# A graph layer on one core: the mixing's offset is added by TensorE inside the edge stream instead of by GpSimd in the node loop

### What is the reference?

```python
xn = layernorm(x)                                   # x: 6250 x 256
x = x + gnn(xn, edges) + mix(xn)                    # both read xn
x = x + moe_ffn(layernorm(x))                       # 16 experts, two for each node

# gnn: feats = xn @ W (4 heads x 64); for each of 100,000 edges a score
#      leaky(self[src] + neigh[dst]) * weight, softmax over the edges of a src node,
#      sum of alpha * feats[dst] into src, bias, relu
# mix: k, v = instance norm of xn @ w_qkv; dots = k^T v per head (8 heads x 64)
#      out = (q @ dots / n) @ w_out + b_out
```

### What was edited?

The offset moves into the mixing in the stream. In the node loop `shift` goes, with the stores to `xb_d`; the last tile of X alone, which holds zeros past the last node, is stored once as `x_last_d`. In the stream X is read from the input `x`, the last tile from `x_last_d`. The offset is loaded as `bout`, the same row on all 128 partitions, and PE adds it as a first product of each group: identity times `bout`, repeated for the tiles of the group, with `start=True`, on which the products with G accumulate.

The mixing takes seven tiles in a step instead of five: steps 16 to 22 (`LAST = 22`), in groups of two, two, two and one. PE runs them behind slots 4, 10, 16 and 22, VectorE adds them ahead of slots 8, 14, 20 and 26. Transposed tiles lie in the last seven tiles of X all along, `xt_late` goes; in step 22 each group's tiles of X are loaded as soon as PE is done with the transposed tiles in their place (`xb_behind`), and `add_mix` waits for each of these loads. Steps 23 to 25 have no mixing. The room of `bout` in the stream is found by laying `max_f` over `z`.

```diff
-    bout = sb("bout", [P, D])                                  # in nodes_and_sort
...
+            sp.wait_ge(x_tail_in, 16)
+            sp.dma_start(m["x_last_d"], X[:, NT - 1, :]).then_inc(x_last_stored, 16)
             sp.wait_ge(wqT_copied, PAIRS)
             sp.dma_start(m["wqT_d"], wqT.rearrange("p g d -> p (g d)")).then_inc(wq_stored, 16)
-            def shifted_out(g):
-                tiles = tiles_of(g)
-                sp.wait_ge(x_shifted, tiles[-1] + 1)
-                sp.dma_start(m["xb_d"][tiles[0] * P:(tiles[-1] + 1) * P, :].rearrange("(t p) d -> p t d", p=P),
-                             X[:, tiles[0]:tiles[-1] + 1, :]).then_inc(xb_stored, 16)
...
-                for g in range(GROUPS):
-                    if i == min(tiles_of(g)[-1] + 1, NT - 1):
-                        shifted_out(g)
...
-            def shift(i):
-                pool.wait_ge(xn_made, i + 1)
-                nc.gpsimd.tensor_tensor(X[:, i, :], X[:, i, :], bout[:], ALU.add).then_inc(x_shifted, 1)
             normalise(0)
             normalise(1)
-            pool.wait_ge(w_in, 16 * (4 + H))
-            for i in range(NT):
-                if i + 2 < NT:
-                    normalise(i + 2)
-                shift(i)
+            for i in range(2, NT):
+                normalise(i)
...
-    DB, MB = 4, 5                                              # in edge_stream
+    DB, MB = 4, 7
     DOTS = -(-NT // DB)
-    MIX = NSB - -(-NT // MB)
+    MIX = DOTS + 3
+    LAST = MIX + NT // MB - 1
     LATE = NSB - 2
+    PARTS = -(-MB // 2)
...
-    max_f, max_b, top = sb("max_f", [HS, P]), sb("max_b", [HS, P]), sb("seg_top", [HS, P])
+    max_f, max_b, top = z[:].rearrange("p h s -> p (h s)"), sb("max_b", [HS, P]), sb("seg_top", [HS, P])
+    bout = sb("bout", [P, D])
...
             def xb(lo, hi):
-                sp.dma_start(X[:, lo:hi, :], m["xb_d"][lo * P:hi * P, :].rearrange("(t p) d -> p t d", p=P)).then_inc(xb_in, 16)
+                if lo == NT - 1:
+                    sp.dma_start(X[:, lo, :], m["x_last_d"]).then_inc(xb_in, 16)
+                else:
+                    sp.dma_start(X[:, lo:hi, :], a["x"][lo * P:hi * P, :].rearrange("(t p) d -> p t d", p=P)).then_inc(xb_in, 16)
...
             kv_batch(0, 0)
             kv_batch(1, 1)
+            sp.dma_start(bout[:], a["b_out"].rearrange("(u n) -> u n", u=1).to_broadcast([P, D])).then_inc(mix_w_in, 16)
             sp.wait_ge(flip_copied, 2)
...
-                elif stage == "mix" and there(k + 1):
-                    sp.wait_ge(mix_psum, (k - MIX + 1) * 3)
-                    if not isinstance(k, int) or k + 1 < LATE:
-                        xt(xt_early, (k - MIX + 1) * MB, MB)
-                    elif k + 1 == LATE:
-                        xb(NT - MB, NT)
-                        sp.wait_ge(half_looked, 2 * NSB)
-                        xt(xt_late[0], (k - MIX + 1) * MB, 4)
-                        xt(xt_late[1][:, 0:1, :], (k - MIX + 1) * MB + 4, 1)
-                    else:
-                        xt(xt_late[0], (k - MIX + 1) * MB, 4)
+                elif stage == "mix" and not (isinstance(k, int) and k >= LAST):
+                    sp.wait_ge(mix_psum, (k - MIX + 1) * PARTS)
+                    xt(xt_early, (k - MIX + 1) * MB, MB)
+                elif stage == "mix" and k == LAST:
+                    for c in range(1, PARTS):
+                        xb_behind(k, c)
...
+            def xb_behind(k, c):
+                at, n = groups(k)[c]
+                sp.wait_ge(mix_psum, (k - MIX) * PARTS + (c + 1))
+                xb(NT - MB + at, NT - MB + at + n)
...
             def mix(k, c):
                 at, n = groups(k)[c]
-                pe.wait_ge(mix_added, (k - MIX) * 3 + (c + 1))
+                pe.wait_ge(mix_added, (k - MIX) * PARTS + (c + 1))
...
+                nc.tensor.matmul(p_mix[:, 0:n * D].rearrange("p (t d) -> p t d", d=D), ident[:],
+                                 bout[:].unsqueeze(1).to_broadcast([P, n, D]), start=True, stop=False)
                 for i in range(at, at + n):
                     for b in range(KB):
-                        ins = nc.tensor.matmul(p_mix[:, (i - at) * D:(i - at + 1) * D], turned_tile(k, i)[:, b * P:(b + 1) * P], G[:, b, :],
-                                               start=(b == 0), stop=(b == KB - 1))
+                        ins = nc.tensor.matmul(p_mix[:, (i - at) * D:(i - at + 1) * D], xt_early[:, i, b * P:(b + 1) * P], G[:, b, :],
+                                               start=False, stop=(i == at + n - 1 and b == KB - 1))
...
-                    if s in (9, 12, 15) and (s - 9) // 3 < len(groups(k)):          # PE
-                        mix(k, (s - 9) // 3)
+                    if s % 6 == 4 and s // 6 < len(groups(k)):
+                        mix(k, s // 6)
...
-                if c == 0:                                                            # add_mix
-                    dve.wait_ge(xb_in, 16 * (4 if isinstance(k, int) and k >= LATE else 3))
-                dve.wait_ge(mix_psum, (k - MIX) * 3 + (c + 1))
+                dve.wait_ge(xb_in, 16 * (4 + c if isinstance(k, int) and k == LAST else 3))
+                dve.wait_ge(mix_psum, (k - MIX) * PARTS + (c + 1))
...
-                    if s in (12, 15, 18) and (s - 12) // 3 < len(groups(k)):        # DVE
-                        add_mix(k, (s - 12) // 3)
+                    if s % 6 == 2 and s > 2 and (s - 8) // 6 < len(groups(k)):
+                        add_mix(k, (s - 8) // 6)
```

More of the change, by code:

```diff
@@ L146, in nodes_and_sort @@
     kv_stored = [sem(f"kv_stored{i}") for i in range(KVB)]
-    x_shifted, xb_stored, wq_stored = sem("x_shifted"), sem("xb_stored"), sem("wq_stored")
+    x_last_stored, wq_stored = sem("x_last_stored"), sem("wq_stored")
     wq_turned, wqT_copied = sem("wq_turned"), sem("wqT_copied")
@@ L250, in _ @@
                              kv_sb[:, i % KVB, :]).then_inc(kv_stored[i % KVB], 16)
-                for g in range(GROUPS):
-                    if i == min(tiles_of(g)[-1] + 1, NT - 1):
-                        shifted_out(g)
             sp.wait_ge(wq_stored, 16)
-            sp.wait_ge(xb_stored, 16 * GROUPS)
+            sp.wait_ge(x_last_stored, 16)
             for par in range(2):
@@ L335, in _ @@
             act.dma_start(attn[:, 0, :], a["a_neigh"].rearrange("(u h) o -> u (h o)", u=1).to_broadcast([P, HF])).then_inc(w_in, 16)
-            act.dma_start(bout[:], a["b_out"].rearrange("(u n) -> u n", u=1).to_broadcast([P, D])).then_inc(w_in, 16)
             def spread(g):
@@ L412, in weights_prepared @@
             def weights_prepared():
-                dve.wait_ge(w_in, 16 * (4 + H))
+                dve.wait_ge(w_in, 16 * (3 + H))
                 for b in range(KB):
@@ L573, in _ @@
             pe.wait_ge(ident_made, 2)
-            pe.wait_ge(w_in, 16 * (4 + H))
+            pe.wait_ge(w_in, 16 * (3 + H))
             for g in range(PAIRS):
@@ L682, in edge_stream @@
     MH, GRP = INNER // 64, INNER // P
-    DB, MB = 4, 5
+    DB, MB = 4, 7
     DOTS = -(-NT // DB)
-    MIX = NSB - -(-NT // MB)
+    MIX = DOTS + 3
+    LAST = MIX + NT // MB - 1
     LATE = NSB - 2
-    assert DOTS == 13 and MIX == 16 and NT - DB * (DOTS - 1) == 1 and LATE % RB == 0
+    assert DOTS == 13 and NT % MB == 0 and NT - DB * (DOTS - 1) == 1 and MIX % RB == 0 and LAST % RB == 0 and LAST < LATE
+    PARTS = -(-MB // 2)
     def sb(name, shape, dt=F32):
@@ L742, in edge_stream @@
     xt_early = X[:, NT - MB:NT, :]
-    xt_late = [hot_t[:].bitcast(F32).rearrange("p (t d) -> p t d", d=D), spread.bitcast(F32).rearrange("p (t d) -> p t d", d=D)]
     lane_p = wide[3][:, 0:P]
@@ L816, in blocks @@
         written(DOTS // RB, MIX // RB, "between")
-        loop(MIX // RB, LATE // RB - 1, "mix", links)
-        written(LATE // RB - 1, TURNS, "mix")
+        loop(MIX // RB, LAST // RB, "mix", links)
+        written(LAST // RB, TURNS, "mix")
     def batch(k):
@@ L823, in groups @@
     def groups(k):
[L825 to L832, removed]
+        if isinstance(k, int) and k > LAST:
+            return []
+        return [(c, min(2, MB - c)) for c in range(0, MB, 2)]
     def there(k):
@@ L927, in step @@
                     rel_out(k + 2)
+                if isinstance(k, int) and k == LAST:
+                    xb_behind(k, 0)
                 if there(k + 3):
@@ L1094, in heads_out @@
                 if part == 0:
-                    pe.wait_ge(mix_w_in, 32)
+                    pe.wait_ge(mix_w_in, 48)
                     pe.wait_ge(dots_copied, 3)
@@ L1113, in mix @@
                 at, n = groups(k)[c]
-                pe.wait_ge(mix_added, (k - MIX) * 3 + (c + 1))
+                pe.wait_ge(mix_added, (k - MIX) * PARTS + (c + 1))
                 if c == 0:
-                    late = isinstance(k, int) and k >= LATE
-                    pe.wait_ge(xt_in, (k - MIX + 1) * 16 + (16 if late else 0))
+                    pe.wait_ge(xt_in, (k - MIX + 1) * 16)
                     pe.wait_ge(g_made, 1)
```

(12 more changed lines are left out.)

### What does the profiler show before the change?

The page is one execution under the profiler, slowest core; times in us unless marked ns, Lnnn a source line. Parts: engine busy times, 40 slices in busy tenths (PEclk is TensorE's granted clock), DMA queues, the critical chain, the costliest instruction groups (busy, mean ns, idle before and its releaser), DMA issues. The chain is left out here.

```text
span 2448.1 us, 39602 instructions
## 1 busy us (share of the span) xinstructions
PE 1659.2 (68%) x7927; PEld 1237.1 (51%) x7928; DVE 1729.4 (71%) x3925; ACT 1394.1 (57%) x4628; POOL 1365.7 (56%) x1295
## 2 busy tenths in 40 slices
PE   3798861116576677677776676765540999999965
PEld 1344431013354454455544454543540999999954
DVE  6988999985588778788766666667970444444468
ACT  2555543322687887878796868785430343444334
POOL 2544420006777777777777777760574566666521
PEclk9999985558677777777788989888555999999988
DMA  6333430014456555454655555542566333333454
GB/s 199 134 147 147 170 113 0 0 44 146 136 164 199 163 172 178 150 195 137 210 149 172 146 152 144 157 117 62 171 84 88 98 105 105 105 105 105 99 174 150
DMA packets 173332, 323.65 MB, mean 132 GB/s; under 512 B 34435, under 2 KB 108720, under 8 KB 173182
## 3 DMA queue, kind: packets, MB, share of 16 engines
q1 hardware_dynamic: 110750, 172.84, 22.0%
q0 software_dynamic: 54176, 140.57, 20.2%
q10 hardware_dynamic: 8256, 8.68, 2.1%
HBM read 248.04 MB, written 73.94 MB: 132 GB/s over the span
## 5 line engine op out<-in xcount | busy, mean ns | idle before, releaser
L953 POOL DMA_INDIRECT big<-feat_d,pair_idx x832 | 815.4, 980 | 281.2 <-issue 189.5
L980 ACT ACTIVATE big<-big 128x64 f32<-128x64 f32 x3328 | 800.4, 333 | 0.8
L1079 PE MATMUL wide<-big 128*128 128x260 f32 x1664 | 614.2, 488 | 203.0 <-DVE big L1380 164.4
L1380 DVE TENSOR_TENSOR big<-big,wide 128x260 f32 x832 | 350.8, 422 | 223.7 <-PE wide L1079 116.3
L1079 PEld LDWEIGHTS wide<-big 128*128 128x128 f32 x1664 | 325.9, 230 | 301.0 <-ACT big L980 169.4
L313 ACT ACTIVATE big<-big 128x896 f32<-128x896 f32 (+2 forms) x153 | 136.9, 895 | 173.4 <-DVE big L538 157.8
L2076 PEld LDWEIGHTS p_h<-xT,w_sb 128*128 128x128 f32 x1808 | 220.5, 193 | 5.7
L2076 PE MATMUL p_h<-xT,w_sb 128*128 128x128 f32 x1808 | 220.9, 276 | 0.0
L2087 PE MATMUL p_o<-w_sb,hT 128*128 128x256 f32 x904 | 213.9, 379 | 1.1 <-DVE w_sb L2025 1.1
L1966 POOL DMA_INDIRECT moe_d<-x_out,x_to x113 | 134.2, 1188 | 134.9 <-DVE x_idx L2005 95.1
L278 POOL TENSOR_SCALAR xn<-X,mean,rstd 128x256 f32<-128x256 f32 x49 | 99.4, 2029 | 184.2 <-PE p_t L616 146.5
(11 more groups left out here) (330 smaller groups left out, 2805.6 us busy)
## 6 DMA issues: line engine op xcount, KB each, us to landing
big<-code_d SPq DMA_DIRECT2D x52, 512.0 KB
kv_d<-big SPq DMA_DIRECT2D x49, 512.0 KB, 2.7
X<-kv_d SPq DMA_DIRECT2D x12, 2048.0 KB, 11.7
big<-in_L_ffn_w_dram SPq DMA_DIRECT2D x32, 512.0 KB, 10.6
b_sb<-in_L_ffn_b_dram SPq DMA_DIRECT2D x113, 128.0 KB, 3.0
big<-feat_d,pair_idx POOLq DMA_INDIRECT x832
big<-moe_d SPq DMA_DIRECT2D x7, 1792.0 KB, 9.9
feat_d<-feat_sb SPq DMA_DIRECT2D x49, 130.0 KB, 2.7
```

The source lines that it names most:

```text
L953: nc.gpsimd.indirect_dma_start(out=rows[:, n // SB % RB, n % SB, :], out_offset=None, in_=m["feat_d"], in_offset=bass.IndirectOffsetOnAxis ...
L980: ins = nc.scalar.activation(rows[:, b, s, cols], rows[:, b, s, cols], ACT.Copy, scale=rows[:, b, s, HF + h:HF + h + 1])
L1079: nc.tensor.matmul(sums[s % RING][:, 0:HF + H], onehot[:, s // GP % 2, s % GP, :], rows[:, b, s, :], start=True, stop=True).then_inc(summe ...
L1380: nc.vector.tensor_tensor(of, of, sums[s % RING][:, 0:HF + H], ALU.add).then_inc(added, 1)
```

### How fast was the old version?

| | |
|---|---|
| runs before, us | 2447.01, 2451.34, 2452.26 (median 2451.34) |
| the profiled execution, us | 2450.17 |
| its span in the trace, us | 2448.1 |
| busy in the span, us | PE 1659.2, DVE 1729.4, ACT 1394.1, POOL 1365.7 |
| mean granted clock of TensorE | 0.818 |

### Faster or slower?

Change in run time: -0.74%.

The change makes the kernel faster: 2430.62 us (median of 4 runs, 2429.13 to 2434.91) against 2451.65 for the kernel before beside it. The ratio is 0.9926 with a 95% interval of 0.991 to 0.9941, some 18 us, while the two medians lie 21 us apart; a second group of five runs gave 0.9918 [0.9905, 0.9932]. The forecast was 2434 us. The profiled execution took 2431.5 us, its span is 2429.7.

A forecast was written before the change was run, and what follows sets the result against it. Node loop bound by VectorE's sort early, nearly balanced late; the stream's second half paced by GpSimd's gathers. Gains of 10.1 us (loop) and 5.8 us (last two steps) sum to 15.9, from 2450.17 to 2434 us; range 2425 to 2445.

The forecast's parts named there:

- The loop: Node loop: without the shift VectorE loses 15 us of stretching, of which 10.1 us shorten the loop (5.7 early, 4.4 late).
- belongs to the two-operand shift: Node loop: VectorE's stall comes from GpSimd's two-operand shift, not from `normalise`, and goes with it; 15 us of stretching.
- the loop gains nothing: Rival, node loop: the stall passes to `normalise`, or TensorE paces more tiles than counted; 2444 us, chance 0.12.
- The mixing steps: Stream, steps with mixing: TensorE's work grows by 5.1 us a step, 0 us reaches the end; other end 16 us.
- my yardstick: Stream: step 20 of the kernel before, 37.7 us with five tiles, taken as a step not waiting for gathers.
- my own limit of 40.5 us a step: Stream: gathers allow 40.5 us for a step of 32; up to that nothing of the mixing's growth reaches the end.
- Two of my signs: Profile, steps 16 to 22: right if VectorE's waits for TensorE stay within 2 us; wrong if steps exceed 42 us.
- mixing steps longer than the gathers: Rival, stream: mixing steps outgrow the gathers, the excess reaches the end; 2450 to 2470 us, chance 0.12.
- The last two steps: End of stream, no mixing: 3.3 us from step 24's scores on, 2.5 us in step 25; together 5.8, bounds 2.5 and 8.
- the tail gains nothing: Rival, end of stream: TensorE idles more without mixing and runs at its lower clock; 2440 us, chance 0.08.
- X in step 22: Stream, step 22: each load of X may be late by up to 5.9 us; the margin covers two of four.
- Loads and stores: Stores to `xb_d` gone, one small store added, `bout` on SP's queue: worth nothing, at worst 5.9 us.

The follow-up runs named there:

- one_op: The changed kernel plus, per node-loop tile, a GpSimd multiplication of X's tile by a constant into an unread buffer: 2440.11 us, ratio 0.9924 to the kernel before.
- old_slots: The changed kernel with the mixing groups back three slots apart, behind slots 9, 12, 15 and 18: 2470.08 us, ratio 1.006 to the kernel before.
- offset_x3: The changed kernel with the offset's product on TensorE made three times in each group: 2466.09 us, ratio 1.0042 to the kernel before.
- stores: The changed kernel with the six stores of X to DRAM put back in the node loop, read by nobody: 2434.58 us, ratio 0.9899 to the kernel before.
- two_op: The changed kernel plus, per node-loop tile, a GpSimd addition of X's tile to itself into an unread buffer: 2441.64 us, ratio 0.9933 to the kernel before.
- write_only: The changed kernel plus, per node-loop tile, a GpSimd memset of an unread buffer, reading nothing: 2431.22 us, ratio 0.9912 to the kernel before.

### Why was the prediction right?

**The loop.** Right in mechanism and size. The stretching that went is 15.5 us where I took 15, and 9.46 us of it shortened the loop where I worked out 10.1. Up to the copy of tile 17, at 159 us in the kernel before, 4.9 us were gained, and 4.5 behind it; the forecast had 5.7 and 4.4. That the stall "belongs to the two-operand shift" was too strong. A `normalise` stretches VectorE too, by 0.2 us at most and some 3 us over the loop (each instruction's time less that of its shape without overlap, summed over the 66 that began under one), and in one_op a short one-operand operation did so for 5.3 us. What the forecast needed holds all the same: `normalise` was there before, with some 2.4 us of the same kind, and hardly any stall passed to it.

Under two operands GpSimd ends at 118.68 and VectorE 0.48 us later, with 0.61 us of work: it was held almost to the end. Under one operand GpSimd ends at 118.24 and VectorE at 118.26: it was slowed, not held. Under a write it was neither. The Trainium skill (SBUF — State Buffer, Who interferes with whom) has GpSimd's reads and VectorE's two-input instructions exclude each other for the whole instruction, and leaves GpSimd's writes alone: the first and the third of these cases agree, the second doesn't. The rival that followed from the rule, that the loop gains nothing, is out.

**The mixing steps.** Right that nothing of their growth reaches the end (-0.8 us), but the growth was undersized: 6.8 us a step and not 5.1. The two more tiles are 2.0 us, as I had them (1.9); the offset is 33.5 / 7 = 4.8 us and not 3.15, for its 56 passes are 0.60 us of TensorE's time each where I took 0.39 on average (0.45 and 0.22). I had priced all of them at the higher clock. Two groups of step 20, the first 1.1 us behind a wait of 5.28 us, in a stretch that was granted 0.60 of the clock, the second in one at 1.00:

```profile
1465.12 2.06 PE L1105 MATMUL wide<-bout,ident 128*128 128x512 f32 x2
...
1474.04 1.12 PE L1105 MATMUL wide<-bout,ident 128*128 128x512 f32 x2 [1.37 <-DVE X L1414]
```

Even at the higher clock two passes take 1.12 us and not 0.90. The room was not where I put it either. Steps 16 to 22 take 41.5 us on average, before 41.3, not under 37.7: they follow the gathers, and step 20 of the kernel before, my yardstick, was the shortest of the seven. By my own limit of 40.5 us a step some of the work would have reached the end; the steps of the kernel before were beyond that limit too, so the comparison with it came out right partly by luck. Two of my signs failed with it: VectorE waits for TensorE by up to 3.1 us and not 2 at most, and steps 16 and 17 take 44.8 and 44.4 us (before 45.6 and 44.8), which I had put down as a sign of being wrong. The rival "mixing steps longer than the gathers" was near: old_slots and offset_x3 are that case, and end slower than the kernel before.

**The last two steps.** Right in mechanism, the size is off: 5.1 + 2.2 = 7.3 us against 5.8. The term that was mis-sized is step 24, 3.3 us. Its yardstick was step 13, which still carries other work of the mixing (G is made in steps 13 to 15); in step 24 without mixing the same stretch takes 23.7 us and not 25.5. Whether that work makes the 1.8 us was not tested. In step 25 VectorE's longest wait for TensorE is now 0.7 us, in place of 2.45. TensorE's granted clock from the scores of step 25 to the end is 0.87, where it was 0.91 before, and the stretch is 7.3 us shorter anyhow: the rival "the tail gains nothing" is out.

**X in step 22.** VectorE waited once for X, 2.65 us, inside the bound of 5.9 and covered by the wait for gathers in step 24.

**Loads and stores.** The stores cost nothing, as said (stores: loop 283.12). That moving `bout` is worth nothing failed: I looked only for who waits for it, and not for what is loaded beside it; that term was put at nothing. It is worth 1.25 us here, 1.6 on average. The last 1.0 us, behind the stream, lies within what that part varies between these runs (746 to 752 us).

### What carries over to other kernels?

That GpSimd has time to spare does not make an elementwise operation on it free: look for the same VectorE instruction with and without it beside, sum the difference, and count only the part that the loop's other limits let through (here 61%). Work added to an engine that does not set the pace stays hidden by its place as much as by its length: an addition that stands several slots ahead of the product that waits for it was worth 32 us. And a load that the slowest chain does not wait for can still delay the one that it waits for.

### What did the runs show of the hardware?

An operation of GpSimd that began first held a two-input instruction of VectorE by up to 0.53 us (the shift) and 0.42 us (two_op, 0.35 on average over 29), by up to 0.21 us (one tensor and a constant, 0.12 over 35) or not at all (only written, 35). The operations took some 0.85, 0.73, 0.98 and 0.84 us. The write did hold one-input operations, as shown above. Where VectorE began first, its two-input instructions kept their time: in two_op's loop 11 of the sort (128x448) overlapped so, and none was stretched by more than 0.01 us. Its predicated copies did not. In two_op 11 of them were joined by GpSimd's operation 0.98 us after their start and took 1.36 to 1.38 us, where those with nothing beside took about 1.15; the memset did the same to three in write_only:

```profile
156.62 1.38 DVE L526 COPY_PREDICATED big<-big 128x896 f32<-128x896 uint32 x1
...
157.60 0.83 POOL L280 TENSOR_TENSOR scratch<-X 128x256 f32<-128x256 f32 x1
...
159.90 1.16 DVE L526 COPY_PREDICATED big<-big 128x896 f32<-128x896 uint32 x1
```

With one more load of 128 KB on ScalarE's queue VectorE's first work, which waits for the edge weights on SP's queue, began at 17.13 and 17.33 us in place of 15.40.
